# The second hop of a graph kernel in another panel order, with lone squares split over a bank, an earlier identity and a fourth turn bank

### Which function is being tuned?

```python
for k in range(2):                                   # layer 0: two hops with adj
    x = tanh(concat([adj @ x, x], axis=1) @ W[k])
deg  = adj.sum(axis=0) + 1.0                         # layer 1: GCN, with adj transposed
dinv = where(deg > 0, rsqrt(deg), 0)
z    = dinv[:, None] * (x @ W)
out  = relu(dinv[:, None] * (adj.T @ z + z) + b)
terms = [x, L @ x]                                   # layer 2: Chebyshev, K = 4, L = adj
for _ in range(2, 4): terms.append(2.0 * (L @ terms[-1]) - terms[-2])
out  = einsum('kni,kio->no', stack(terms), weight)
attn = softmax(leaky_relu(a_self.T[:, :, None] + a_neigh.T[:, None, :], 0.2)
               + -1e10 * (1 - A))                    # layer 3: attention over adj, 8 heads
out  = relu(einsum('hij,jhd->ihd', attn, feats) + bias)
```

### What was edited?

The second hop takes the panels in the order 0, 7, 1, 6, 2, 5, 3, 4. Within a panel the columns that were saved turned come first and those to be turned again last. A pull goes through its pairs from the last to the diagonal one, only the diagonal pair waits for the raised diagonal, and the diagonal is raised just before the pulled sums are added. A lone square alternates between both halves of its bank, and DVE adds both halves. The identity matrix is built by DVE at the start, the small loads are issued by GpSimd (POOL) in place of ACT, and the panels of `x` are loaded one behind each of the next squares, each with its own semaphore. HOP1's turns use four PSUM banks in place of three. Degrees are found at the first panel of HOP2. The sums are evicted in another order (`take_halves`), and in the third Chebyshev stage ACT and DVE each take one half of the bank.

```diff
-ROW_ORDER = {HOP1: range(PANELS), HOP2: (6, 7, 5, 4, 3, 2, 1, 0), ...
+ROW_ORDER = {HOP1: range(PANELS), HOP2: (0, 7, 1, 6, 2, 5, 3, 4), ...
...
+    if stage == HOP2:
+        return sorted(range(PANELS - 1, i - 1, -1), key=lambda k: is_again(i, k))
...
+def is_again(i, k):
+    return not is_early(i, k)
...
-PULL_AFTER = {6: 7, 7: 6, 5: 6, 4: 5, 3: 6, 2: 6, 1: 7}
+PULL_AFTER = {0: 7, 7: 7, 1: 6, 6: 7, 2: 6, 5: 7, 3: 6}
...
 def pulls(i):
-    return [(PULL, i, c) for c in range(i // 2, QUARTERS)]
+    return [(PULL, i, c) for c in range(QUARTERS - 1, i // 2 - 1, -1)]
...
-    seq += column_pulls(6) + column_pulls(5) + pulls(0) + column_pulls(4) + column_pulls(3) + column_pulls(2)
-    seq += belows(6) + column_pulls(1) + belows(5) + belows(4) + column_pulls(0)
-    seq += belows(3) + belows(2) + belows(1) + belows(0)
+    seq += column_pulls(6) + column_pulls(5) + column_pulls(4) + pulls(ROW_ORDER[HOP2][-1])
+    seq += column_pulls(3) + column_pulls(2) + column_pulls(1) + belows(6) + belows(5) + belows(4)
+    seq += column_pulls(0) + belows(3) + belows(2) + belows(1) + belows(0)
...
+            bank = use % (MORE_BANKS if square[0] == HOP1 else TURN_BANKS)
...
             load(LOAD_LIST[0])
-            for i in range(PANELS):
-                sp.dma_start(rows_of(x0, i), rows_of(x_rows, i)).then_inc(x_loaded, 16)
-            for square in LOAD_LIST[1:]:
+            for n, square in enumerate(LOAD_LIST[1:]):
                 load(square)
+                if n < PANELS:
+                    sp.dma_start(rows_of(x0, n), rows_of(x_rows, n)).then_inc(x_loaded[n], 16)
...
-                    need(pe, evacuated, use - TURN_BANKS + 1)
+                    need(pe, evacuated, TURN_FREE[use])
...
-                        ins = pe.matmul(bank[side(r), :], vectors[:, k * PB + b, 0, :], slot_of(SLOT[square])[:, b, :],
-                                        start=(b == 0), stop=(b == PB - 1))
+                        lone = len(held) == 1
+                        ins = pe.matmul(bank[side(b if lone else r), :], vectors[:, k * PB + b, 0, :],
+                                        slot_of(SLOT[square])[:, b, :], start=(b <= lone), stop=(b >= PB - 1 - lone))
...
             def pull_row(i):
                 pe.wait_ge(z_ready, ROW_ORDER[HOP2].index(i) + 1)
-                pe.wait_ge(diagonal_raised, ROW_ORDER[HOP2].index(i) + 1)
                 for item in pulls(i):
                     n, bank = SENT_NO[item], bank_of(item)
+                    if item == pulls(i)[-1]:
+                        pe.wait_ge(diagonal_raised, ROW_ORDER[HOP2].index(i) + 1)
...
-                if p == 1:
+                if k == PANELS - 1 and i == ROW_ORDER[HOP2][0]:
                     pe.wait_ge(rows_taken, ROWS_NO["hop1", PANELS - 1] + 1)
...
+            def take_third(i):
+                far = is_far(CHEB3, i, i)
+                half = slice(0, F) if i else slice(0, P)
+                act.wait_ge(multiplied, LAST_OF[CHEB3, i, far] + 1)
+                await_sums(act, CHEB3, i)
+                act.activation(sums_of(CHEB3, i)[half, :], (pe_far if far else pe_near)[half, :], ACT.Copy)\
+                    .then_inc(far_taken if far else near_taken, 1)
...
-                act.activation(half_of(stage, i)[half, :], pe_near[F:P, :], ACT.Copy).then_inc(halved, 1)
-                act.activation(sums_of(stage, i)[half, :], pe_near[0:F, :], ACT.Copy).then_inc(near_taken, 1)
+                other = flip_side(stage, i)
+                act.activation(half_of(stage, i), pe_near[:, :], ACT.Copy).then_inc(near_taken, 1)
+                act.wait_ge(near_taken, NEAR_NO[stage, i] + 1)
+                act.activation(sums_of(stage, i)[half, :], half_of(stage, i)[other, :], ACT.Copy).then_inc(halved, 1)
...
+            own = half_sums[:, 0, 0:QUAD]
+            rows_no = half_sums[:, 1, 0:QUAD]
+            mark(dve.memset(ident[:, :], 0.0))
+            link(dve.memset(own[:, 0:1], 0.0))
+            for width in (1, 2, 4, 8, 16):
+                link(dve.tensor_scalar(own[:, width:2 * width], own[:, 0:width], float(width), None, ALU.add))
+            link(dve.transpose(rows_no, own))
+            for start in range(0, P, QUAD):
+                quad = slice(start, start + QUAD)
+                dve.tensor_tensor(ident[quad, quad], own[quad, :], rows_no[quad, :], ALU.is_equal).then_inc(consts_ready, 1)
...
+                    if lone:
+                        link(dve.tensor_tensor(to, bank_of(item)[0:F, :], to, ALU.add))
                     dve.tensor_tensor(to, bank_of(item)[half, :], to, ALU.add).then_inc(sent_taken, 1)
...
             def rows_hop2(i):
                 add_halves(HOP2, i)
+                if i == ROW_ORDER[HOP2][0]:
+                    find_degrees()
                 norm_hop2(i)
-                raise_diagonal(i)
```

More of the change, by code:

```diff
@@ L13 @@
 P = 128
+QUAD = 32
 N, F = 4096, 64
@@ L22 @@
 TILES = 4
-TURN_BANKS = 3
+TURN_BANKS, MORE_BANKS = 3, 4
 RING = 10
@@ L47 @@
 S_EVEN, S_ODD, S_C2 = range(3)
-ROW_ORDER = {HOP1: range(PANELS), HOP2: (6, 7, 5, 4, 3, 2, 1, 0), CHEB1: range(PANELS - 1, -1, -1),
+ROW_ORDER = {HOP1: range(PANELS), HOP2: (0, 7, 1, 6, 2, 5, 3, 4), CHEB1: range(PANELS - 1, -1, -1),
              CHEB2: range(PANELS), CHEB3: (1, 7, 0, 6, 5, 2, 4, 3)}
@@ L71, in is_early @@
     return i > 3 or (k - i) % 2 == 0
+def is_again(i, k):
+    return not is_early(i, k)
 def is_turned(stage, i, k):
-    return stage == HOP1 or stage == HOP2 and not is_early(i, k)
+    return stage == HOP1 or stage == HOP2 and is_again(i, k)
 def is_kept(stage, i, k):
-    return k < i or is_early(i, k) if stage == HOP1 else True
+    return k < i or is_early(i, k) if stage == HOP1 else not is_early(i, k)
 def squares(stage):
@@ L166, in loads_of @@
     if stage == PULL:
-        return [(PULL if is_early(i, k) else HOP2, i, k) for k in pair(i, c)]
+        return [(HOP2 if is_again(i, k) else PULL, i, k) for k in pair(i, c)]
     if stage == BELOW:
@@ L219, with turn_banks @@
 SLOT, LOADS, AFTER = places()
+def turn_banks():
+    of, free, last = [], [], {}
+    for square in TURN_LIST:
+        for _ in range(PB):
+            use = len(of)
+            bank = use % (MORE_BANKS if square[0] == HOP1 else TURN_BANKS)
+            of.append(bank)
+            free.append(last.get(bank, -1) + 1)
+            last[bank] = use
+    return of, free
+TURN_BANK, TURN_FREE = turn_banks()
 def saves():
@@ L279, in bank_order @@
         rows += [("hop2", i) for i in hop2_due(p, "rows")]
-        if k == i:
+        if k == columns(HOP2, i)[0]:
             flips.append(("x1", i))
-    rows += [("hop2", i) for i in late_rows() + [0]]
+    rows += [("hop2", i) for i in late_rows() + [ROW_ORDER[HOP2][-1]]]
     rows += [("pulled", k) for k in range(PANELS - 1, -1, -1)]
@@ L396, in build @@
         stored = [sem(f"stored{s}") for s in range(TILES)]
-        x_loaded = sem("x_loaded")
+        x_loaded = [sem(f"x_loaded{i}") for i in range(PANELS)]
         small_loaded = sem("small_loaded")
@@ L466, in bank_of, with turn_bank @@
             return (pe_near, pe_turn[2])[BROUGHT_NO[item] % 2]
+        def turn_bank(use):
+            return (pe_turn + [pe_more])[TURN_BANK[use]]
         def swap_bank(b):
@@ L624, in _ @@
         def _(pool):
-            pool.memset(ident[:, :], 0.0).then_inc(consts_zeroed, 1)
+            for source, w, k in wb_loads:
+                for half in range(2):
+                    pool.dma_start(wb[F * half:F * half + F, w:w + k, F * half:F * half + F], source)\
+                        .then_inc(small_loaded, 16)
+            for i, source in enumerate(rows_loads):
+                pool.dma_start(per_row[:, i, :], source.partition_broadcast(P)).then_inc(small_loaded, 16)
             for i, count in enumerate((heads_read, probs_ready, probs_turned, probs_copied)):
                 pool.memset(lead[:, 2, i:i + 1], 0.0).then_inc(count, 1)
[L628 to L631, removed]
             pool.memset(pulled_acc[:, :, :], 0.0).then_inc(consts_zeroed, 1)
@@ L675, in turn @@
                     use = PB * n + b
-                    need(pe, evacuated, use - TURN_BANKS + 1)
+                    need(pe, evacuated, TURN_FREE[use])
                     for m in range(PB):
-                        ins = pe.transpose(pe_turn[use % TURN_BANKS][:, m * P:(m + 1) * P],
+                        ins = pe.transpose(turn_bank(use)[:, m * P:(m + 1) * P],
                                            source[:, m, b * P:(b + 1) * P], ident[:, :])
@@ L732, in pull_row @@
                 pe.wait_ge(z_ready, ROW_ORDER[HOP2].index(i) + 1)
-                pe.wait_ge(diagonal_raised, ROW_ORDER[HOP2].index(i) + 1)
                 for item in pulls(i):
                     n, bank = SENT_NO[item], bank_of(item)
+                    if item == pulls(i)[-1]:
+                        pe.wait_ge(diagonal_raised, ROW_ORDER[HOP2].index(i) + 1)
                     if n == 0:
                         pe.wait_ge(far_taken, FAR_NO[CHEB1, PANELS - 2])
```

(84 more changed lines are left out.)

2 lines of the change are left out of this document (removed).

### Where does the old version spend its time?

One profiled execution on the slowest core, in us unless ns is written; L12 is line 12 of the kernel. 1 busy time (PEld: TensorE's weight loads), 2 busy tenths in 40 slices (PEclk: granted clock), 3 DMA queues, 4 the chain that ended last, 5 costly groups with the idle time before them and its releaser, 6 DMA issues.

```text
span 1068.1 us, 11935 instructions
## 1 busy us (share of the span) xinstructions
PE 943.2 (88%) x4288; PEld 458.6 (43%) x4288; DVE 476.4 (45%) x1320; ACT 261.9 (25%) x715; POOL 68.2 (6%) x78
## 2 busy tenths in 40 slices
PE   3999999999997899998998899999999999989400
PEld 3555555655562344442332343444434444334200
DVE  4777567457443633331475412432124211444357
ACT  2666655555542123231000031100000000011000
POOL 1000000000000000000000010112102200000172
PEclk9999999999999899999999999999999999999755
DMA  9999999999999799999999999999989998994021
GB/s 275 404 400 407 406 405 415 411 411 412 409 426 379 253 391 407 395 410 389 392 390 402 404 421 422 419 372 347 338 299 368 363 350 315 382 422 162 21 44 30
DMA packets 117103, 375.64 MB, mean 352 GB/s; under 512 B 21168, under 2 KB 21168, under 8 KB 89264
## 3 DMA queue, kind: packets, MB, share of 16 engines
q1 hardware_dynamic: 102256, 297.81, 73.1%
q10 hardware_dynamic: 11200, 67.57, 15.3%
q0 software_dynamic: 3584, 9.44, 2.8%
HBM read 305.59 MB, written 69.21 MB: 351 GB/s over the span
## 4 chain that ended last, share of the span: by engine, by line
PE 78%; DMA 9%; DVE 5%; ACT 3%; issue 2%; POOL 2%; SPq 1%; ACTq 0%; POOLq 0%; DVEq 0%
PE pe_far L705 27%; PE pe_near L708 17%; PE pe_turn L678 12%; DMA arena<-in_adj_dram 5%; PE pe_rows L778 5%; PE pe_more L742 3%; PE pe_far L742 3%; PE pe_near L726 2%; PE pe_turn L726 2%; POOL vectors L651 2%; PE pe_far L708 2%; PE pe_turn L754 2%; DMA arena<-turned_scratch 2%; PE pe_flip L771 1%; DMA vectors<-in_x_dram 1%
## 5 line engine op out<-in xcount | busy, mean ns | idle before, releaser
L705 PE MATMUL pe_far<-arena,vectors 128*128 128x512 f32 x672 | 295.4, 593 | 0.6 <-DVE vectors L1467 0.5
L708 PE MATMUL pe_near<-arena,vectors 128*64 128x512 f32 x880 | 216.4, 606 | 8.7 <-ACT sums L1046 5.8
L1030 ACT ACTIVATE arena<-pe_turn 128x512 f32<-128x512 f32 x304 | 173.7, 597 | 123.0 <-PE pe_turn L678 121.7
L705 PEld LDWEIGHTS pe_far<-arena,vectors 128*128 128x128 f32 x672 | 124.8, 191 | 141.8 <-issue 134.4
L678 PE MATMUL pe_turn<-ident,arena 128*128 128x128 f32 x1216 | 164.4, 281 | 21.3 <-POOL ident L629 11.2
L1226 DVE MAX8 top<-arena 128x8 f32<-128x512 f32 x256 | 158.2, 680 | 35.0 <-DMA arena<-in_adj_dram 33.4
L678 PEld LDWEIGHTS pe_turn<-ident,arena 128*128 128x128 f32 x1216 | 136.2, 143 | 74.7 <-issue 43.3
L708 PEld LDWEIGHTS pe_near<-arena,vectors 128*64 128x64 f32 x880 | 57.2, 137 | 111.5 <-issue 91.1
L641 POOL DMA_INDIRECT pulled_sums<-in_adj_dram,cut_no_u x32 | 30.6, 956 | 821.5 <-DVE vectors L1219 600.6
L1454 DVE TENSOR_TENSOR sums<-pe_far,sums 64x512 f32<-64x512 f32 x14 | 9.6, 683 | 150.0 <-PE pe_far L705 150.0
L754 PE MATMUL pe_turn<-arena,vectors 128*64 128x512 f32 x224 | 52.4, 609 | 5.1 <-DMA arena<-in_adj_dram 5.1
(11 more groups left out here) (135 smaller groups left out, 596.2 us busy)
## 6 DMA issues: line engine op xcount, KB each, us to landing
arena<-turned_scratch SPq DMA_DIRECT2D x153, 1024.0 KB, 8.7
arena<-in_adj_dram SPq DMA_DIRECT2D x128, 1024.0 KB, 17.7
turned_scratch<-arena ACTq DMA_DIRECT2D x64, 1024.0 KB, 8.0
vectors<-in_x_dram SPq DMA_DIRECT2D x8, 128.0 KB, 6.4
feats_scratch<-below SPq DMA_DIRECT2D x8, 128.0 KB, 3.5
out_dram<-shared SPq DMA_DIRECT2D x3, 256.0 KB, 2.6
pulled_sums<-in_adj_dram,cut_no_u POOLq DMA_INDIRECT x32, 7.4
vectors<-feats_scratch,neighbour_u POOLq DMA_INDIRECT x32, 2.5
```

Source lines behind the costliest of these rows:

```text
L705: ins = pe.matmul(bank[:, :], vectors[:, k * PB + b, slot:slot + 2, :].rearrange("p a f -> p (a f)"), tile, start=(first and b == 0), stop ...
L708: ins = pe.matmul(bank[side(b), :], vectors[:, k * PB + b, slot, :], tile, start=(first and b < 2), stop=(last and b >= 2))
L1030: act.activation(tile_of(square)[:, b, :], pe_turn[use % TURN_BANKS][:, :], ACT.Copy, accum_out=total if square[0] == HOP1 else None).then ...
```

### How long did it take before?

| What | Value |
|---|---|
| Median of three runs (lowest to highest) | 1075.73 us (1074.08 to 1078.96) |
| The profiled execution's own time | 1069.94 us |
| Span of the profiled execution | 1068.1 us |
| Mean granted TensorE clock | 0.963 |
| PE busy | 943.2 us (88%) |
| VectorE (DVE) busy | 476.4 us (45%) |
| ACT busy | 261.9 us (25%) |
| HBM read / written | 305.59 MB / 69.21 MB, 351 GB/s over the span |

### What was expected?

It took PE (first hop) and the DMA (after the turn to the second hop) as alternating limits. Start 7, turn 8, lone squares 5, third Chebyshev stage with fourth bank 2: 22 us off 1075.73, or 1054 us, range 1040 to 1067.

### Faster or slower?

Change in run time: -0.47%.

Over 20 runs of each the kernel took 1070.72 us after the change (1067.69 to 1077.7) and 1077.97 us before it (1070.03 to 1081.35). These are medians, 7.3 us apart. The ratio estimated over all the runs is 0.9953, with a 95% interval of 0.9934 to 0.9971: about 5.1 us faster, where 22 were forecast. The profiled execution after took 1077.7 us of its own (span 1075.9 us), at the slow end of its runs, and that of before 1069.94 us, at the fast end of its own.

The account below looks back on a forecast made before the run.

Parts of the forecast that it names:

- four pulls: Where the DMA limits: the 14 us of PE freed by eight lone squares is mostly hidden there, so 5 us counted.
- The early start: Kernel start: PE waits 11.2 us for POOL's identity; with DVE building it the first square's landing decides; 7 us off.
- The turn to the second hop: Around 330 to 390 us: wait on sums goes, parts of the eviction waits go, DMA can fill its dip; 8 us.
- The dip from 320 to 360 us: Turn to the second hop: DMA can fill its dip, 60 us at 320 in place of 410 GB/s, 13 us of transfers.
- its way to be slower: Second hop: turned squares held in ten slots delay loads; losing the 22 us and 10 more gives about 1086 us.
- the wait of 5.9 us: Turn to the second hop: PE's wait on the sums goes, four panel 0 squares preceding the one needing the last panel.
- Lone squares: x8 instructions split over both halves take about half of 3.65 us; eight free about 14 us of PE, 5 counted.
- The third Chebyshev stage and the fourth bank: Third Chebyshev stage and fourth bank: put at 2 us together.

### Why was the prediction wrong?

The change gained 5.1 us where 22 were forecast, for two reasons: loads that set the pace, which the sum allowed for only at four pulls, and one line that it put at nothing. The main one is the loads: with the loads and saves outside the first hop cut to half in both kernels, the change was worth 13.2 us (1042.37 against 1055.55), so some 8 of the missing 17 us are savings on PE that end in waits for loads. The other is shown by a single edit. In a line that the diff as shown above leaves out, the change moves the row products of panel 1 of the GCN sums (`pulled_sums`) behind the products that finish column 0 of these sums. DVE's norm of panel 1 then stands between column 0 and the rows of panel 0, and PE waits 5.0 us for it. From the first of the late run of loads of turned squares to the first product below the diagonal that takes a pair of squares it took 23.4 us in place of 16.3, and that product took 6.03 us in place of 4.01, at a granted clock of 0.84 from 600 to 620 us. With that line alone put back the kernel took 0.9901 of the time before in place of 0.9953, 5.6 us less, and the stretch was 16.3 us again.

- **The early start, forecast at 7 us from the identity alone: 8.9 us for the whole start, right in size with some luck.** With DVE's identity, small loads on POOL, `x` loaded by panel and a fourth turn bank alone in the kernel before, it took 1068.02 us against 1076.76, by the ratio 8.9 us less. PE's first turn began only 5.0 us earlier, its second 9.0; the second part goes with loading `x` panel by panel between the squares, which the sum did not count. In the kernel after, the first hop waits 22.3 us for loads, so PE's lead of 10.4 us at the end of that hop is not a lead of the DMA, which had moved 127 to 128 MB by 320 us in both. The traces show the gain in the dip of the DMA behind the hop, from 320 to 360 us: 368 in place of 296 GB/s with the start alone.
- **The turn to the second hop, forecast at 8 us: this term failed; the order was worth 1.7 us, not distinguishable from nothing.** That is the gain lost when the old order was put back in the kernel after. The dip from 320 to 360 us did fill, from 296 to 407 GB/s, as forecast. But a filled dip is a gain only if the loads stay ahead, and from 360 to 460 us the rate fell from 394 to 350 GB/s. By 460 us both kernels had moved 179 MB. The prediction named the holding of squares in the ten slots as its way to be slower, and then kept the 8 us whole in the sum. With the pulls (the second use of a square, which frees its slot) made earlier the rate from 360 to 460 us was 391 GB/s and the kernel took 3.8 us less than after. Held slots are not all of it: with the old order put back the rate there was still 356 GB/s, and why is open. And the wait of 5.9 us was misread: it was put down to the last panel of the first hop, but in the trace it is the rows of the second panel taken in the second hop, whose sums queue on DVE behind the first panel's norm (341.65 to 347.20 us before, 351.04 to 356.58 after). Neither order takes that away: it was 5.4 us after, and with four like it 11.9; with the old order put back it was one wait of 5.4.
- **Lone squares, forecast at 5 us: 3.4 us where PE sets the pace, none seen in the ledger below.** One lone square, which has no partner for the other half of its bank, takes 1.94 us in place of 3.65, as forecast. The products below the diagonal from panel 3 on, with two lone squares among them, took 54.8 us before (608.39 to 663.23) and 51.4 us with the moved line put back (602.50 to 653.92). The other six lie in earlier stages, and no run took them apart. In the kernel after as it is, 2.0 of the 3.4 us went to the slow first of these products.
- **The third Chebyshev stage and the fourth bank, forecast at 2 us: possible, not shown.** From the first product of the first Chebyshev stage to the last feature product it took 340.7, 342.2 and 343.8 us in the three traces without the change of that stage, and 339.2 to 342.1 in the five with it. The means lie 2.2 us apart, no more than traces of one kind do. The fourth bank was not measured apart from the start.

The ledger, in which each figure from a ratio is open by 3 to 5 us: 8.9 us from the start, less 5.6 us for the moved line, leaves 3.3, and 3.3 is what the kernel after gained with the old panel order. The order adds 1.7. Counted the other way, of the missing 17 us some 8 went in waits for loads, 5.0 in the wait for DVE, which still stood in the kernel with half the bytes, and the rest, about 4 by difference, was never there or went to causes that no run separated. No run had both half the bytes and the line put back.

### What carries over to other kernels?

When a diff reorders a sequence, price each moved line by what the next engine must do between it and its consumer: one row product moved behind a 12 us block cost 5.6 us here, more than the new panel order (1.7 us) or the lone squares brought. Where the DMA runs at its rate for hundreds of microseconds, compare bytes moved by fixed times, not PE's lead: a filled dip counts only if the loads are still ahead at the next saturated stretch. And count the slots that a new order holds; a danger named for the slower case belongs in the likeliest sum too.

### What did the hardware show that was not expected?

The spread between runs may come with the DMA's load. With half the bytes outside the first hop, four runs each stayed within 1.5 us (1055.52 to 1056.97 and 1041.8 to 1043.3), while fourteen of the kernel before, taken beside them, ranged over 11.2 us (1069.56 to 1080.73). Bytes are not all of it, or so few runs say little: five runs with the early start alone and all the bytes stayed within 3.4 us.

Loads from `adj` and loads of saved turned squares do not run at the same rate. In the column stage of the kernel after, where squares come from `adj`, one of 1,048,576 bytes comes every 2.65 to 2.71 us, and PE waits 0.72 to 0.77 us before each:

```profile
547.63 1.94 PE L790 MATMUL pe_turn<-arena,vectors 128*64 128x512 f32 x8 [0.77 <-DMA arena<-in_adj_dram]
550.28 1.94 PE L790 MATMUL pe_turn<-arena,vectors 128*64 128x512 f32 x8 [0.72 <-DMA arena<-in_adj_dram]
552.99 1.94 PE L790 MATMUL pe_turn<-arena,vectors 128*64 128x512 f32 x8 [0.77 <-DMA arena<-in_adj_dram]
```

The windows of that stage and of the later run of turned loads, in the same kernel:

```profile
500.00:550.00 50.00, 44.35 (x202) 15.62 (x200) 24.41 (x72) 4.00 (x7) 0.00 (x0) 0.97 1.05 387
...
660.00:680.00 20.00, 18.27 (x82) 6.87 (x80) 5.82 (x10) 2.36 (x4) 0.00 (x0) 1.00 1.01 422
```

The Trainium skill, page "DMA: Bandwidth & Descriptors", section Bandwidth, gives 435 GB/s as the ceiling on the SBUF side; the windows here stay below it, at 422 and 387 GB/s. The DMA is busy throughout in both (shares of 1.05 and 1.01), and before the same two kinds of load ran at 390 GB/s (480 to 540 us) and 424 GB/s (660 to 680 us). Why they differ was not tested.
